# Cross attention on one core: TensorE's order within a step, with the split products in three blocks instead of five

## The chip, the cores and the metric

The kernel runs on one core of a Trainium2 chip, as one program. The metric is the device time of an execution in microseconds (us); the median of several runs is compared.

## What is computed

The reference is a decoder of two layers over `x` of shape (2, 512, 128), with a context `ctx` of 77 tokens per batch. Six blocks follow one another, each a residual on a layer norm of `x`: attention without softmax, cross attention with 8 heads, a routed feed-forward layer, causal attention with 8 heads, masked cross attention, and a second routed feed-forward layer. The change touches the second block:

```python
xn = _layernorm(x, gamma_media, beta_media)      # x is ctx here, 77 tokens
ln = _layernorm(latents, gamma_lat, beta_lat)    # latents is the normed x, 512 tokens
q = ln @ Wq + bq
kv = jnp.concatenate([xn, ln], axis=1) @ Wkv + bkv
...
sim = jnp.einsum('bhid,bhjd->bhij', q * DH ** -0.5, k)
attn = jax.nn.softmax(sim, axis=-1)
out = jnp.einsum('bhij,bhjd->bhid', attn, v)
return out.transpose(0, 2, 1, 3).reshape(b, -1, INNER) @ Wo + bo
```

So each of 16 pairs of batch and head has scores of 512 queries against 589 keys (512 of `x`, 77 of the context; the kernel pads to 592).

## The kernel before

Each engine's program is written out by hand, in order; semaphores alone tie the engines together. Nothing is reordered at run time: an engine that waits holds up all that stands behind it in its program.

The cross attention runs as 16 steps, `gh` = 0 to 15, batch 0 first. Step `gh` finishes head `gh` and prepares head `gh + 1`. These are the pieces of a step:

- **turn 0 to 4** (`x_turn_first` for 0 and 1, `x_turn` for the rest): TensorE transposes the probabilities of head `gh` by chunks of 128 keys (chunk 4: the 77 context tokens), four transposes a chunk, as plain fp32 products with the identity `consts`. ScalarE copies the result out of PSUM rounded to fp32r (`x_turned_hi`, tile `pT_hi`: the **high half**); VectorE takes the rest (`x_turned_lo`, `pT_lo`: the **low half**).
- **weigh 0 to 4** (`x_weigh`): three split products per chunk, high by high, low by high and high by low, of the turned probabilities with the tokens, into bank `X_U`. A weigh needs both halves of its chunk.
- **scores 0 to 3** (`scores`): a tile of 128 queries of head `gh + 1` against all 592 keys, two banks by three split products of 296 columns. Tiles alternate between two pairs of banks (`X_S`), so scores 2 wait for exp 0 of the same head, and scores 3 for exp 1. VectorE takes the negative maximum of a tile (`max_scores`), ScalarE the exponential with its sum (`exp_scores`, **exp 0 to 3**; the sum is read by a second short instruction), VectorE the reciprocal (`reciprocals`), GpSimd multiplies (`normalise`). The first turn of the next step needs the first three tiles normalised for its first six transposes, and the fourth for the last two.
- **queries** (`x_queries`): three split products of 512 columns for head `gh + 2`, into a bank of scores 2, so they wait for exp 2.
- **project** (`project`): four plain fp32 products (eight passes) of head `gh - 1`'s result with its output weights. They need `uT`, ScalarE's copy of bank `X_U`, which follows the last weigh of the step before.

Split products work on fp32r tiles; transposes and project work on fp32. "Block" is a run of split products with no fp32 product in it. `X_LATE` places work of other stages into single steps: on TensorE behind scores 0 and project, on VectorE and ScalarE behind the halves of chunks 0 and 1. VectorE's order in a step is: low 0, low 1, late work, maximum 0 and 1, low 2, reciprocal 0, maximum 2, reciprocal 1, low 3, maximum 3, reciprocal 2, low 4, reciprocal 3, the low half of the queries. ScalarE's is: `uT`, high 0, high 1, late work, exp 0, high 2, exp 1, high 3, high 4, exp 2, exp 3, queries.

TensorE's order in a step begins at line 1607: first turn; scores 0; project; late work; weigh 0; turn 2; scores 1; weigh 1; turn 3; scores 2; turn 4; scores 3; weigh 2; queries; weigh 3; weigh 4. Its split products stand in five blocks: scores 0; weigh 0; scores 1 and weigh 1; scores 2; scores 3 to weigh 4.

Of the kernel before, what the change touches and what calls it, by code (L numbers as in the profile page):

```python
# [92 lines left out]
X_FILL = [[("hidden", 0)], [("hidden", 1)], [("chunk", 0)], [("chunk", 1)], [("chunk", 2)]]  # L93
# [24 lines left out]
def follow(do, items):  # L118

    for name, *args in items:  # L120
        if name in do:
            do[name](*args)


def build(nc, t):

    ctx = ExitStack()
    with ctx:
# [195 lines left out]
        def v_index(kind, b):  # L324
            return (0 if kind == "X" else B) + b
# [291 lines left out]
        def _(act):  # L617
# [32 lines left out]
            def f_gelu(n):  # L650
                if n >= F_CHUNKS:
                    return
                b, k = F_UNITS[n // NM]
                m = n % NM
                if k is None:
                    bias = col("F_b1m", 1, m)
                else:
                    if m == 0:
                        act.wait_ge(f_ld[b][k], 4 * 16)
                    bias = F_b1e[b][k][:, m:m + 1]  # L660
                gelu(n, bank[F_H[n % 2]], ACT.Gelu_apprx_tanh, bias)
# [27 lines left out]
            def m_gates_piece(b):  # L689
# [3 lines left out]
            do = {"turnx": turnx, "tokens": tokens, "F_gate": f_gate, "hidden": f_gelu, "chunk": lambda n: f_gelu(n + 2),  # L693
                  "E_q": e_q_piece, "E_exp": e_exp_piece, "E_t": e_t_piece,
                  "M_lang": m_lang, "M_best": m_best, "M_gates": m_gates_piece}
# [37 lines left out]
            def exp_scores(gh, j):  # L733

                hd, i = Head(gh), ORDER[j]
                act.wait_ge(max_ready, gh * NT + j + 1)
                if gh >= 2:
                    act.wait_ge(t_mm, Head(gh - 1).c0)
                if hd.kind == "X":
                    src = psum[:, X_S[j % 2][0]:X_S[j % 2][1] + 1, 0:SX // 2]  # L740
                    dst = probs[hd.p][:, i, :].rearrange("p (a n) -> p a n", a=2)
                else:
                    src, dst = bank[D_S[j % 2]][:, 0:hd.keys(i)], probs[hd.p][:, i, 0:hd.keys(i)]
                a.activation(dst, src, ACT.Exp, bias=neg_max[:, hd.p, i:i + 1],  # L744
                             accum_out=sums[:, hd.p, i:i + 1]).then_inc(exp_done, 1)

            def x_turned_hi(gh, k):
                hd = Head(gh)
                act.wait_ge(t_mm, hd.c0 + k + 1)
                if gh:  # L750
                    act.wait_ge(v_mm, Head(gh - 1).c0 + k + 1)
                n = C if k == NT else P
                a.copy(pT_hi[k][0:n, :], bank[X_T[k % 2]][0:n, :]).then_inc(pT_hi_s, 1)  # L753
# [29 lines left out]
            for gh in range(HEADS):  # L783
                more = gh + 1 < HEADS
                if gh:
                    weighted(gh - 1)
                x_turned_hi(gh, 0)
                x_turned_hi(gh, 1)
                follow(do, X_LATE.get(gh, []))
                exp_scores(gh + 1, 0) if more else follow(do, X_FILL[0])  # L790
                x_turned_hi(gh, 2)
                exp_scores(gh + 1, 1) if more else follow(do, X_FILL[1])
                x_turned_hi(gh, 3)
                x_turned_hi(gh, 4)
                exp_scores(gh + 1, 2) if more else follow(do, X_FILL[2])
                exp_scores(gh + 1, 3) if more else follow(do, X_FILL[3])
                if gh + 2 < HEADS:
                    x_query_hi(gh + 2)
# [7 lines left out]
            for gh in range(HEADS, 2 * HEADS):  # L806
                more = gh + 1 < 2 * HEADS
# [467 lines left out]
        def _(pe):  # L1275
# [107 lines left out]
            def m_b2(b):  # L1383

                pe.wait_ge(m_gT, b + 1)
                for i in range(NT):
# [3 lines left out]
            do = {"turnx": turnx, "keys": keys, "tokens": tokens, "F_gate": f_gate, "hidden": f_hidden, "chunk": f_chunk,  # L1390
                  "E_q": e_q_piece, "E_s": e_s_piece, "E_t": e_t_piece, "E_o": e_o_piece,
                  "values": values_of, "M_router": m_router, "M_gates": m_gates_piece, "M_b2": m_b2}
# [24 lines left out]
            def scores(gh, j):  # L1417
                hd, i = Head(gh), ORDER[j]
                n = gh * NT + j
                if hd.h == 0 and j == 0:  # L1420
                    pe.wait_ge(keys_ready, v_index(hd.kind, hd.b) + 1)
                if n >= 2:
                    pe.wait_ge(exp_done, n - 1)
                pe.wait_ge(q_ready, gh + 1)
                w, b = slice(i * P, (i + 1) * P), hd.b
                if hd.kind == "X":
                    for half in range(2):
                        r = slice(half * SX // 2, (half + 1) * SX // 2)
                        last = mm3(bank[X_S[j % 2][half]][:, 0:SX // 2], q_hi[hd.p][:, w], q_lo[hd.p][:, w],
                                   k_hi[b][:, r], k_lo[b][:, r])  # L1430
                else:
                    if n == NT * HEADS + 1:
                        pe.wait_ge(d_v_ready, 1)
                    dst, n = bank[D_S[j % 2]], hd.keys(i)
                    mm3(dst[:, 0:n], q_hi[hd.p][:, w], q_lo[hd.p][:, w], k_hi[b][:, 0:n], k_lo[b][:, 0:n], True, False)
                    last = mm(dst[:, n - P:n], ident_bf[:], causal_bf[:], False, True)
                last.then_inc(s_mm, 1)
# [19 lines left out]
            def x_turn(gh, k):  # L1457
                pe.wait_ge(pT_lo_s, Head(gh).c0 + k - 1)
                for i in range(NT):
                    last = x_turn_tile(gh, k, i)  # L1460
                last.then_inc(t_mm, 1)

            def x_weigh(gh, k):
                hd = Head(gh)
                n, l_hi, l_lo = P, tok_hi[hd.b][:, k % NT, :], tok_lo[hd.b][:, k % NT, :]
                if k == NT:
                    n, l_hi, l_lo = C, c_hi[:, hd.b, :], c_lo[:, hd.b, :]
                if k == 0:
                    if hd.h == 0:
                        pe.wait_ge(tok_ready, hd.b + 1)  # L1470
                        pe.wait_ge(c_tok_ready, 1)
                    if gh:
                        pe.wait_ge(u_ready, gh)
                pe.wait_ge(pT_hi_s, hd.c0 + k + 1)
                mm(bank[X_U], l_hi, pT_hi[k][0:n, :], k == 0, False)
                mm(bank[X_U], l_lo, pT_hi[k][0:n, :], False, False)
                pe.wait_ge(pT_lo_s, hd.c0 + k + 1)
                mm(bank[X_U], l_hi, pT_lo[k][0:n, :], False, k == NT).then_inc(v_mm, 1)
# [23 lines left out]
            def project(gh):  # L1502

                hd = Head(gh)
                bk, w = (X_W, X_V) if hd.kind == "X" else (D_W_BANK, D_Wo)
                pe.wait_ge(u_ready, gh + 1)
                if hd.h == 0 and hd.b:
                    pe.wait_ge(x_written[0], W_OF[hd.kind][1])
                for i in range(NT):
                    last = mm(tile_of(bk, i), uT[hd.p][:, i * P:(i + 1) * P], w[:, hd.h, :], hd.h == 0 and i == 0,  # L1510
                              hd.h == H - 1)
                last.then_inc(o_mm, 1)
# [94 lines left out]
            for gh in range(HEADS):  # L1607
                more = gh + 1 < HEADS
                x_turn_first(gh)
                scores(gh + 1, 0) if more else follow(do, X_FILL[0])  # L1610
                if gh:
                    project(gh - 1)
                follow(do, X_LATE.get(gh, []))
                if gh == 1:
                    pe.wait_ge(ln_xT, ln_index("X", 1) + 1)
                elif gh == 2:
                    pe.wait_ge(tok_ready, 2)
                elif gh == 11:
                    pe.wait_ge(ln_xT, ln_index("F", 0) + 1)
                elif gh == 12:  # L1620
                    pe.wait_ge(f_pick, 1)
                x_weigh(gh, 0)
                x_turn(gh, 2)
                scores(gh + 1, 1) if more else follow(do, X_FILL[1])
                x_weigh(gh, 1)
                x_turn(gh, 3)
                scores(gh + 1, 2) if more else follow(do, X_FILL[2])
                x_turn(gh, 4)
                scores(gh + 1, 3) if more else follow(do, X_FILL[3])
                x_weigh(gh, 2)  # L1630
                if gh + 2 < HEADS:
                    x_queries(gh + 2)
                x_weigh(gh, 3)
                x_weigh(gh, 4)
# [37 lines left out]
            for gh in range(HEADS, 2 * HEADS):  # L1672
                more = gh + 1 < 2 * HEADS
# [105 lines left out]
```

## Time and profile before

| what | us |
| --- | --- |
| median of 3 runs | 539.72 (538.0 to 540.29) |
| the profiled execution | 538.13 |
| its span, first to last instruction | 536.1 |
| TensorE busy in the span | 491.8 |
| VectorE, ScalarE, GpSimd busy | 305.1, 278.6, 192.4 |

The times of single instructions come from the one profiled execution; a term worked out from them is first a term against its 538.13 us. Ends of TensorE's products are modelled in the profile, so the starts of its instructions are the safer numbers, and the distance from one start to the next is what a product costs in its place.

### The profile page before, as it was taken

How to read it: one execution, taken by the hardware profiler on the slowest of the kernel's cores; microseconds unless marked ns; L12 is line 12 of the kernel's file. 1: busy time of each engine (PE TensorE's matmuls, PEld its weight loads, DVE VectorE, ACT ScalarE, POOL GpSimd, SP SyncE). 2: the span in 40 equal slices, each digit the busy share in tenths (PEclk: the TensorE clock that was granted, in tenths of full speed). 3: DMA queues.
4: the chain of work that ended last, by engine and by line, in shares of the span. 5: the costliest groups of instructions: out<-in, count | busy, mean ns of one | idle time of the engine just before them, and what ended most of it. 6: DMA issues, size and time to landing. Idle time of an engine off the chain costs nothing.

```text
span 536.1 us, 8979 instructions
## 1 busy us (share of the span) xinstructions
PE 491.8 (92%) x3156; PEld 417.7 (78%) x3156; DVE 305.1 (57%) x852; ACT 278.6 (52%) x592; POOL 192.4 (36%) x290
## 2 busy tenths in 40 slices
PE   4986898999999999998899999999998999889997
PEld 2875677888888888787787676777767788879996
DVE  5457767777778677823636655575677223431211
ACT  2123665657665656565445554546555355564442
POOL 3224333433343234531526766576674001000000
PEclk9988999999999999999999999999999999999999
DMA  8900000000000002001700000000000000000000
GB/s 240 285 2 0 1 2 0 2 1 1 1 1 2 1 17 73 0 1 49 199 1 2 20 21 1 21 21 21 0 21 1 1 1 2 0 1 21 0 2 21
DMA packets 17441, 14.17 MB, mean 26 GB/s; under 512 B 2899, under 2 KB 14325, under 8 KB 17397
## 3 DMA queue, kind: packets, MB, share of 16 engines
q1 hardware_dynamic: 17397, 13.60, 9.1%
q8 instruction: 26, 0.43, 0.3%
q14 instruction: 18, 0.15, 0.1%
HBM read 13.07 MB, written 0.52 MB: 25 GB/s over the span
## 4 chain that ended last, share of the span: by engine, by line
PE 66%; DVE 14%; POOL 7%; ACT 6%; issue 4%; DMA 1%; SPq 0%; POOLq 0%; DVEq 0%; ACTq 0%
PE psum L1277 57%; PE psum L1442 6%; POOL q_lo L480 3%; DVE neg_max L1053 3%; PE psum L1488 2%; DVE pT_lo L1074 2%; POOL probs L487 2%; DVE xhat L853 2%; ACT q_hi L759 1%; PE psum L1291 1%; ACT pT_hi L753 1%; DMA A_wqkvT<-A_wqkvT_dram 1%; ACT probs L744 1%; DVE bn L842 1%; POOL rstd L441 1%
## 5 line engine op out<-in xcount | busy, mean ns | idle before, releaser
L744 ACT ACTIVATE probs<-psum,neg_max 128x592 f32<-128x592 f32 (+4 forms) x128 | 82.2, 642 | 94.5 <-DVE neg_max L1053 94.3
L487 POOL TENSOR_SCALAR probs<-probs,rdenom 128x589 f32<-128x589 f32 (+4 forms) x128 | 82.2, 647 | 129.7 <-DVE rdenom L1068 129.2
L1053 DVE TENSOR_REDUCE neg_max<-psum 128x1 f32<-128x592 f32 (+4 forms) x128 | 79.9, 626 | 39.4 <-PE psum L1277 39.2
L1277 PE MATMUL psum<-k_hi,q_hi 128*128 128x296 f32 (+1 forms) x192 | 71.2, 371 | 3.6 <-DVE q_lo L1036 2.1
L1277 PEld LDWEIGHTS psum<-M_w,h_full 128*128 128x128 f32 x512 | 66.7, 191 | 5.7
L648 ACT ACTIVATE h_full<-psum,M_b 128x512 f32<-128x512 f32 x64 | 43.9, 687 | 52.0 <-PE psum L1277 51.3
L1277 PE MATMUL psum<-M_w,h_full 128*128 128x128 f32 x512 | 67.1, 274 | 0.0
L1074 DVE TENSOR_TENSOR pT_lo<-psum,pT_hi 128x512 fp32r<-128x512 f32 (+1 forms) x80 | 53.1, 680 | 24.0 <-ACT pT_hi L753 23.9
L1277 PE MATMUL psum<-z_hi,w_hi 128*128 128x512 f32 x120 | 58.5, 487 | 4.3 <-ACT probs L744 1.7
L1277 PE MATMUL psum<-k_hi,q_lo 128*128 128x296 f32 (+1 forms) x192 | 59.3, 309 | 0.0
L1277 PE MATMUL psum<-k_lo,q_hi 128*128 128x296 f32 (+1 forms) x192 | 59.3, 309 | 0.0
L753 ACT CAST pT_hi<-psum 128x512 fp32r<-128x512 f32 (+1 forms) x80 | 45.1, 584 | 11.3 <-PE psum L1442 11.3
L1277 PE MATMUL psum<-z_lo,w_hi 128*128 128x512 f32 x120 | 47.5, 396 | 0.9 <-DVE z_lo L863 0.9
L1277 PE MATMUL psum<-pT,values 128*128 128x128 f32 (+3 forms) x128 | 47.6, 454 | 0.8 <-DVE pT L1082 0.8
L1277 PE MATMUL psum<-z_hi,w_lo 128*128 128x512 f32 x120 | 47.4, 395 | 0.0
L1442 PE MATMUL psum<-consts,probs 128*128 128x128 f32 (+1 forms) x320 | 46.2, 274 | 1.2 <-POOL probs L487 0.5
L1260 DVE SCALAR_TENSOR_TENSOR x<-psum,gates,x 128x128 f32<-128x128 f32 x64 | 18.0, 344 | 51.2 <-PE psum L1277 51.2
L1442 PEld LDWEIGHTS psum<-consts,probs 128*128 128x128 f32 (+1 forms) x320 | 38.4, 142 | 9.6 <-DVE pT_lo L1074 1.8
L1277 PEld LDWEIGHTS psum<-k_hi,q_hi 128*128 128x128 f32 x192 | 36.8, 192 | 8.1 <-ACT probs L744 2.9
L1277 PEld LDWEIGHTS psum<-k_lo,q_hi 128*128 128x128 f32 x192 | 37.1, 193 | 2.5
L1277 PEld LDWEIGHTS psum<-k_hi,q_lo 128*128 128x128 f32 x192 | 36.8, 191 | 0.7
L1488 PEld LDWEIGHTS psum<-consts,probs 128*128 128x128 f32 x160 | 19.4, 141 | 18.2 <-POOL probs L487 12.7
(240 smaller groups left out, 926.4 us busy)
## 6 DMA issues: line engine op xcount, KB each, us to landing
M_w<-M_w_dram SPq DMA_DIRECT2D x8, 256.0 KB, 2.7
F_W1e<-F_W1e_dram SPq DMA_DIRECT2D x4, 256.0 KB, 2.9
F_W2e<-F_W2e_dram SPq DMA_DIRECT2D x4, 256.0 KB, 3.0
consts<-consts_dram SPq DMA_DIRECT2D x1, 524.5 KB, 5.6
x<-x_dram SPq DMA_DIRECT2D x2, 256.0 KB, 3.1
X_WqT<-X_WqT_dram SPq DMA_DIRECT2D x1, 512.0 KB, 6.7
X_WkT<-X_WkvT_dram SPq DMA_DIRECT2D x1, 512.0 KB, 7.9
X_WvT<-X_WkvT_dram SPq DMA_DIRECT2D x1, 512.0 KB, 6.7
```

The costliest lines, as they stand in the source:

```text
L480: g.tensor_tensor(q_lo[p][:], q_full[p][:], q_hi[p][:], ALU.subtract).then_inc(q_ready, 1)
L487: g.tensor_scalar(probs[hd.p][:, i, 0:n], probs[hd.p][:, i, 0:n], rdenom[:, hd.p, i:i + 1], 1.0, ALU.mult, ALU.mult).then_inc(probs_ready, 1)
L648: a.activation(h_full[g % 4][:], src, func, bias=bias).then_inc(h_gelu, 1)
L744: a.activation(dst, src, ACT.Exp, bias=neg_max[:, hd.p, i:i + 1], accum_out=sums[:, hd.p, i:i + 1]).then_inc(exp_done, 1)
L753: a.copy(pT_hi[k][0:n, :], bank[X_T[k % 2]][0:n, :]).then_inc(pT_hi_s, 1)
L853: last = v.tensor_scalar(xhat[b][:, i, :], x[b][:, i, :], mv[:, b, i, 0:1], rstd[:, b, i:i + 1], ALU.subtract, ALU.mult)
L1053: v.tensor_reduce(neg_max[:, hd.p, i:i + 1], scores, axes, ALU.max, negate=True).then_inc(max_ready, 1)
L1074: v.tensor_tensor(pT_lo[k][0:n, :], bank[X_T[k % 2]][0:n, :], pT_hi[k][0:n, :], ALU.subtract).then_inc(pT_lo_s, 1)
L1260: last = v.scalar_tensor_tensor(x[b][:, i, :], bank[M_Y[u % 2]][:, i * P:(i + 1) * P], gates[b][:, i, e:e + 1], x[b][:, i, :], ALU.mult, A ...
L1277: return nc.tensor.matmul(out, lhsT, rhs, start=start, stop=stop, skip_group_check=True)
L1442: return nc.tensor.transpose(bank[X_T[k % 2]][0:n, i * P:(i + 1) * P], probs[gh % 2][:, i, k * P:k * P + n], ident)
L1488: last = nc.tensor.transpose(bank[D_T[k % 2]][:, i * P:(i + 1) * P], probs[hd.p][:, i, c * P:(c + 1) * P], ident)
```

## The change

TensorE's order in a step becomes: first turn; project; scores 0; late work; weigh 0; scores 1; weigh 1; turn 2; turn 3; scores 2; scores 3; turn 4; weigh 2; queries; weigh 3; weigh 4. The split products now stand in three blocks: scores 0 to weigh 1; scores 2 and 3; weigh 2 to weigh 4. On ScalarE, exp 2 moves ahead of high 4. VectorE and GpSimd keep their order, and no instruction is added or taken away.

```diff
                 x_turned_hi(gh, 3)
+                exp_scores(gh + 1, 2) if more else follow(do, X_FILL[2])
                 x_turned_hi(gh, 4)
-                exp_scores(gh + 1, 2) if more else follow(do, X_FILL[2])
                 exp_scores(gh + 1, 3) if more else follow(do, X_FILL[3])
...
                 x_turn_first(gh)
-                scores(gh + 1, 0) if more else follow(do, X_FILL[0])
                 if gh:
                     project(gh - 1)
+                scores(gh + 1, 0) if more else follow(do, X_FILL[0])
                 follow(do, X_LATE.get(gh, []))
...
                 x_weigh(gh, 0)
-                x_turn(gh, 2)
                 scores(gh + 1, 1) if more else follow(do, X_FILL[1])
                 x_weigh(gh, 1)
+                x_turn(gh, 2)
                 x_turn(gh, 3)
                 scores(gh + 1, 2) if more else follow(do, X_FILL[2])
+                scores(gh + 1, 3) if more else follow(do, X_FILL[3])
                 x_turn(gh, 4)
-                scores(gh + 1, 3) if more else follow(do, X_FILL[3])
                 x_weigh(gh, 2)
```

How the instructions stand on TensorE, where turn 2 is taken from its place between weigh 0 (its last two products are the first two rows; the numbers are those of the buffers) and scores 1 (`k_hi`, `k_lo` are the keys' halves, `q_hi`, `q_lo` the queries'):

```order
 L1277 MATMUL psum<-pT_hi_80,tok_lo_76 128x512
 L1277 MATMUL psum<-pT_lo_85,tok_hi_74 128x512
-L1442 MATMUL psum<-consts,probs 128x128 x4
 L1277 MATMUL psum<-k_hi,q_hi 128x296
 L1277 MATMUL psum<-k_lo,q_hi 128x296
```

Scores 1 now follow weigh 0 at once, and the four transposes of turn 2 are gone from here.

The same program further on, behind weigh 1, whose last two products are the first two rows:

```order
 L1277 MATMUL psum<-pT_hi_81,tok_lo_76 128x512
 L1277 MATMUL psum<-pT_lo_86,tok_hi_74 128x512
-L1442 MATMUL psum<-consts,probs 128x128 x4
+L1442 MATMUL psum<-consts,probs 128x128 x8
+L1277 MATMUL psum<-k_hi,q_hi 128x296
+L1277 MATMUL psum<-k_lo,q_hi 128x296
```

Turn 2 stands here now, with turn 3 in one group of eight, and behind it a second score tile, scores 3, which moves ahead of turn 4.

On ScalarE, the end of a step, from exp 1 to the copy `uT` of the next step (`L744` is an exp, `L753` a high half, `L730` the queries):

```order
 L744 ACTIVATE probs,sums<-psum,neg_max 128x592
 L753 CAST pT_hi_83<-psum 128x512
-L753 CAST pT_hi_84<-psum 77x512
-L744 ACTIVATE probs,sums<-psum,neg_max 128x592 x2
+L744 ACTIVATE probs,sums<-psum,neg_max 128x592
+L753 CAST pT_hi_84<-psum 77x512
+L744 ACTIVATE probs,sums<-psum,neg_max 128x592
 L730 ACTIVATE q_hi<-psum,X_r 128x512
 L774 COPY uT<-psum 128x512
```

Exp 2 moves ahead of the high half of chunk 4; the high half of chunk 2 keeps its place ahead of exp 1.

## Rows read from the trace of the kernel before

**Rows 1.** The page: busy time of each engine, its share of the span, instructions.

```profile
PE 491.8 (92%) x3156; PEld 417.7 (78%) x3156; DVE 305.1 (57%) x852; ACT 278.6 (52%) x592; POOL 192.4 (36%) x290
```

**Rows 2.** Steps 1, 5 and 7: length, each engine's busy time, granted clock, DMA.

```profile
68.30:80.81 12.51, 11.40 (x75) 9.96 (x74) 7.78 (x19) 8.07 (x17) 3.86 (x7) 1.00 0.01 3
...
115.47:127.31 11.84, 11.17 (x72) 9.52 (x71) 9.61 (x25) 6.95 (x15) 3.90 (x7) 1.00 0.01 1
...
138.00:148.66 10.66, 10.66 (x72) 9.49 (x70) 7.77 (x19) 7.05 (x15) 3.86 (x7) 1.00 0.00 0
```

**Rows 3.** Timeline of TensorE (PE), step 7: start, duration, line, operation, count.

```profile
138.00 1.04 PE L1442 MATMUL psum<-consts,probs 128*128 128x128 f32 x8
...
138.79 0.38 PE L1277 MATMUL psum<-k_hi,q_hi 128*128 128x296 f32 x1
139.01 0.29 PE L1277 MATMUL psum<-k_lo,q_hi 128*128 128x296 f32 x1
...
139.68 1.05 PE L1277 MATMUL psum<-X_V,uT 128*128 128x128 f32 x8
...
140.49 0.47 PE L1277 MATMUL psum<-pT_hi,tok_hi 128*128 128x512 f32 x1
...
141.26 0.60 PE L1442 MATMUL psum<-consts,probs 128*128 128x128 f32 x4
...
141.62 0.38 PE L1277 MATMUL psum<-k_hi,q_hi 128*128 128x296 f32 x1
...
142.52 0.39 PE L1277 MATMUL psum<-pT_hi,tok_hi 128*128 128x512 f32 x1
...
143.21 0.60 PE L1442 MATMUL psum<-consts,probs 128*128 128x128 f32 x4
...
144.47 0.60 PE L1442 MATMUL psum<-consts,probs 128*77 128x128 f32 x4
...
146.48 0.50 PE L1277 MATMUL psum<-z_hi,w_hi 128*128 128x512 f32 x1
...
148.66 1.04 PE L1442 MATMUL psum<-consts,probs 128*128 128x128 f32 x8
...
149.45 0.38 PE L1277 MATMUL psum<-k_hi,q_hi 128*128 128x296 f32 x1
```

**Rows 4.** Timeline of VectorE (DVE), ScalarE (ACT) and GpSimd (POOL), step 7: idle in brackets.

```profile
139.58 1.29 DVE L1074 TENSOR_TENSOR pT_lo<-psum,pT_hi 128x512 fp32r<-128x512 f32 x2 [1.05 <-ACT pT_hi L753]
...
143.41 0.68 DVE L1074 TENSOR_TENSOR pT_lo<-psum,pT_hi 128x512 fp32r<-128x512 f32 x1
...
144.67 0.78 DVE L1053 TENSOR_REDUCE neg_max<-psum 128x1 f32<-128x592 f32 x1 [0.31 <-PE psum L1277]
...
145.10 0.58 ACT L753 CAST pT_hi<-psum 77x512 fp32r<-77x512 f32 x1 [0.25 <-PE psum L1442]
...
148.39 0.76 POOL L487 TENSOR_SCALAR probs<-probs,rdenom 128x589 f32<-128x589 f32 x1 [0.29 <-DVE rdenom L1068]
...
148.86 0.58 ACT L774 COPY uT<-psum 128x512 f32<-128x512 f32 x1 [0.43 <-PE psum L1277]
```

**Rows 5.** Timeline of all engines in step 5, from the sum's read of exp 0.

```profile
121.58 0.20 ACT L744 ACTIVATION_READ_ACCUMULATOR probs<-psum,neg_max 128x1 f32 x1
...
121.67 0.58 ACT L753 CAST pT_hi<-psum 128x512 fp32r<-128x512 f32 x1
...
121.83 0.41 PE L1277 MATMUL psum<-k_hi,q_hi 128*128 128x296 f32 x1 [0.54 <-ACT probs L744]
...
122.14 0.77 ACT L744 ACTIVATE probs<-psum,neg_max 128x592 f32<-128x592 f32 x1
...
122.28 0.69 DVE L1074 TENSOR_TENSOR pT_lo<-psum,pT_hi 128x512 fp32r<-128x512 f32 x1 [0.71 <-ACT pT_hi L753]
...
122.78 0.21 ACT L744 ACTIVATION_READ_ACCUMULATOR probs<-psum,neg_max 128x1 f32 x1
...
126.99 0.76 POOL L487 TENSOR_SCALAR probs<-probs,rdenom 128x589 f32<-128x589 f32 x1 [0.29 <-DVE rdenom L1068]
```

## Prediction

> **What bounds the kernel now.** I read the page's busy shares first, then the busy time step by step, then one plain step engine by engine, last a step in which VectorE is late. TensorE is busy for 92% of the span [rows 1]. The cross attention runs from 57.7 to 240.8 us in sixteen steps, one per head and batch. In five of them (4, 6, 7, 8, 13; 10.66 to 10.70 us, step 7 stands for them) TensorE is busy for as long as the step lasts, at a granted clock of 1.00, the upper level [rows 2]: the step is TensorE's own work, and the clock has nothing to give. In steps 1, 2, 11 and 12 (12.2 to 12.8 us; step 1 stands for them) TensorE idles for over a microsecond, 12.51 less 11.40 busy, ahead of the first weigh, for late work of other stages. In steps 3, 5, 9, 10 and 14 (10.97 to 11.84) VectorE is late; their mark is that the low half of chunk 2 idles before it and was released by ScalarE, five rows like the one at 122.28 [rows 5].
>
> The plain step hides a second limit just under the first. Call N the end of the last normalise on GpSimd: 148.39 + 0.76 = 149.15. The last two transposes of the first turn wait for it, and the next scores start at 149.45 [rows 3, 4], 0.30 behind N. In all plain steps N lies 0.4 to 0.5 behind the start of the first turn. So the chain on VectorE that leads to N is as long as TensorE's step, with no slack worth naming, and a cheaper order on TensorE alone would wait there.
>
> **The change: fewer changes of kind.** A block of split products starts slowly: the first of the scores takes 0.22 to the next (138.79 to 139.01), the rest 0.134 each, (139.68 - 139.01) / 5 [rows 3]. Gathering leaves three such starts of five, which looks like 2 x 0.085 = 0.17 per step. But the turns before a block pay it back: eight transposes and a score tile take 1.68 (138.00 to 139.68), four and a tile 1.26 (143.21 to 144.47), so four more cost 0.42, 0.105 each, while a group of four alone is followed after 0.36 (141.26 to 141.62), not 0.42. The next product starts 0.07 early and then runs 0.085 long. Turn 2, turn 3 and two score tiles cost 2 x 1.26 = 2.52 apart, and 1.68 + 6 x 0.134 = 2.48 together. I cost the gathering at -0.04 to 0 per joint; the far bound is -0.17 per step. The Trainium skill (TensorE: Matmul & The Clock Gate, section "LDWEIGHTS (loading the stationary operand)") gives a weight load as its columns over 1.2 in ns, some 107 ns for 128 columns. By that rule, as an estimate, a row of transposes is paced by weight loads and the order cannot shorten it; the trace agrees (0.105 each).
>
> **The queries' wait goes.** The queries wait for exp 2, which on ScalarE stands behind the high half of chunk 4. Their first product lasts 0.50 where others of 512 columns last 0.40 [rows 3]: 0.10, and a little idle. With exp 2 one place earlier it is ready before TensorE has turned chunk 4 and weighed chunk 2: -0.10 to -0.17 per step.
>
> **Turn 2 moves behind scores 1 and weigh 1: the costly part.** On ScalarE the high half of chunk 2 stays ahead of exp 1. Today turn 2 is done early and exp 1 waits for its maximum only; now both wait for turn 2, and scores 3, which stands two places nearer, needs exp 1, because two pairs of banks hold the scores. From the start of turn 2 I count: to the high half 0.63 (144.47 to 145.10), to exp 1 0.47 (121.67 to 122.14), to its sum's read 0.64, that read 0.21, to TensorE 0.05 (121.58 + 0.20 to 121.83) [rows 3 to 5]: 2.00. TensorE reaches scores 3 after turn 2, turn 3 and scores 2, 1.68. A new wait of 0.32, and 0.10 for a first product that starts after a wait: +0.42. Behind it stand chunk 4, the weighs and the queries, and whoever waits for them. TensorE's own step is then 10.66 - 0.17 + 0.42 = 10.91, or 10.98 with the smaller gain at the queries.
>
> The same move also lengthens the way to N. From N to turn 2 TensorE now runs: rest of the first turn 0.30 (0.38 if the project behind it does not start early), project 0.81 (139.68 to 140.49), scores 0 0.89 (138.79 to 139.68), weigh 0 0.69 (as 142.52 to 143.21), scores 1 0.80 (six products of 0.134), weigh 1 0.69 [rows 3]: 4.18 to 4.26. From turn 2 on: 0.63 to the high half, 0.61 to the low half (121.67 to 122.28), and then VectorE without a pause to N, 122.28 to 126.99 + 0.76, 5.47 [rows 5]. Sum 10.89 to 10.97. In the plain step of before VectorE had 0.31 of idle ahead of the third maximum [rows 4]; that goes. Both loops say about the same: 10.89 to 10.98 for 10.66, **+0.23 to +0.32 per plain step**, and I take 0.29.
>
> **Where it counts.** Steps 1, 2, 11 and 12 wait ahead of weigh 0, and run from there on as a plain step, with turn 2 as late: the same. Step 0 too. In steps 3, 5, 9, 10 and 14 the low half of chunk 2 is released by exp 0 and the high half behind it, as late as the new turn 2 would make it, so N does not move: 0. Step 15 has no scores left: 0. Ten steps x 0.29 = +2.9 us. What follows (residual, layer norm, routing) hangs on the last project and shifts whole.
>
> **Project ahead of scores 0.** The project needs uT from ScalarE, which starts 0.20 behind the first turn's start (148.66 to 148.86) and lasts 0.58 [rows 3, 4]; with 0.05 to TensorE, 0.83, where the project could start at 0.79. Scores 0 covered this, now only the first turn does. Cost 0.04 to 0.12 (with a slow first product) if the turn is not late by itself; with the loop over N it is, so I take 0. Scores 0 end 0.81 later, at 139.68 + 0.81 and what a last product outlasts its turn, 0.29 - 0.13: 140.65; VectorE is at the low halves of chunks 0 and 1 until 139.58 + 1.29 = 140.87 [rows 3, 4], so their maximum starts when it did.
>
> **Sum.** The profiled execution took 538.13 us (span 536.1); with +2.9 it is 541.0. The runs' median is 539.72, so the forecast on that scale is 542.6, or +0.54%. The bounds per step give +2.3 to +3.2; the runs themselves spread from 538.0 to 540.3, so I give this case 541.2 to 544.4.
>
> **The rivals.**
> Nearly no change: VectorE's way from the low half of chunk 2 to N is not 5.47 but shorter, since in step 5 it is taken with everything late at once. In the plain step it took 149.15 - 143.41 = 5.74 with the idle of 0.31 in it [rows 4], 5.43 without. If GpSimd and VectorE get out of each other's way and it falls to 5.3, and the wait of scores 3 is covered by slack further on, a step gains only 0.1: +1, 540.7. For it: TensorE's work itself does not grow. Chance 0.27.
>
> Faster: the 0.085 at a block's start is a true cost of changing kind, and exp 1 is ready when scores 3 comes. Then 0.17 + 0.17 per step fall away, in 15 steps 5 us: 534.7. It decides at exp 1: it must end within 1.63 of the start of turn 2, and the rows add up to 1.95. Against it stands also N, which allows nothing below 10.6. Chance 0.10.
>
> Slower than forecast: project waits for uT in each step, because TensorE reaches the turn earlier than N lets me think, 0.12 x 14 = 1.7 more, or the wait of scores 3 also hits the five late steps: in step 5 exp 1 ends 1.16 behind the start of scores 2 (122.78 + 0.21 to 121.83) [rows 5], where scores 2 take 0.9, so 0.26 + 0.10 each. The five late steps then add 5 x 0.36 = 1.8: 544.3 with the first alone, 546.1 with both. Chance 0.13.
>
> That the change does not do what it says: in steps 1, 2, 11 and 12 the late items stand between scores 0 and weigh 0 and keep a fourth block. As a block's start costs nothing in my sum, it moves nothing.
>
> **How the numbers follow.** Forecast 0.50, nearly no change 0.27, faster 0.10, slower than forecast 0.13. About 0.5% (2.7 us) is what a measurement of this kernel can tell from no change, and my forecast lies just on the far side of it: of its 0.50 I put 0.35 above 542.4 and 0.15 below. So slower 0.35 + 0.13 = 0.48, within 0.5% 0.27 + 0.15 = 0.42, faster 0.10. The range leaves out the faster case and the top of the slow one: 538.3 to 545.6.
>
> **What would show it.** In a plain step of the changed kernel: turn 2 and 3 as one group of eight; an idle of about 0.3 on TensorE ahead of scores 3, ended by ScalarE's exp; the queries' first product at 0.40; VectorE without idle from the low half of chunk 2 to the last reciprocal; a step of 10.9 to 11.0. The steps with late work on VectorE stay as long as they were. The forecast is wrong if scores 3 start without a wait, or if plain steps get below 10.6.

## The result

| | before | after |
| --- | --- | --- |
| median of 9 runs each, us | 538.68 (537.43 to 540.29) | 542.88 (540.48 to 545.07) |
| profiled execution, span, us | 538.13, 536.1 | 541.78, 539.8 |

The ratio is 1.008, 95% interval 1.0053 to 1.0107: the change makes the kernel slower, by more than the 0.5% that can be told from nothing. The forecast was 542.6 us, +0.54%.

The page of the changed kernel, busy time of each engine, answers to [rows 1]:

```profile
span 539.8 us, 8979 instructions
...
PE 493.7 (91%) x3156; PEld 420.5 (78%) x3156; DVE 306.5 (57%) x852; ACT 278.7 (52%) x592; POOL 192.6 (36%) x290
```

TensorE's busy time hardly moved while the span grew: TensorE waits more. Steps 1, 6 and 7 (length, each engine's busy time, granted clock, DMA), beside [rows 2]:

```profile
69.20:82.04 12.84, 11.56 (x75) 10.15 (x74) 7.96 (x19) 7.97 (x17) 3.85 (x7) 1.00 0.01 3
128.99:140.02 11.03, 10.86 (x71) 9.67 (x70) 7.97 (x19) 7.06 (x15) 3.92 (x7) 1.00 0.01 2
140.02:151.04 11.02, 10.84 (x72) 9.66 (x70) 7.98 (x19) 7.06 (x15) 3.90 (x7) 1.00 0.00 0
```

A plain step lasts 11.02 to 11.03 us, where it lasted 10.66 to 10.70, and TensorE now idles 0.18 of it by the modelled ends. The clock is 1.00 as before. The waits of TensorE from 57 us to the end of the stage name the idle; first the changed kernel (total, times, longest), then the same row of the kernel before:

```profile
PE psum L1277 <- ACT probs L744: 4.4, 14, 1.7
```

```profile
PE psum L1277 <- ACT probs L744: 0.9, 2, 0.5
```

One of the fourteen, the longest (1.7), lies ahead of the first step, and so does its counterpart before, just outside the window. Two more, in steps 5 and 14, stood there before. Eleven are new, one to a step, all ahead of scores 3 and of 0.17 to 0.18. Step 7 of the changed kernel, all engines, in order of time (PEld is a weight load), answers to [rows 3, 4]:

```profile
139.81 0.77 POOL L487 TENSOR_SCALAR probs<-probs,rdenom 128x589 f32<-128x589 f32 x1 [0.29 <-DVE rdenom L1068]
...
140.02 1.05 PE L1442 MATMUL psum<-consts,probs 128*128 128x128 f32 x8
140.22 0.59 ACT L774 COPY uT<-psum 128x512 f32<-128x512 f32 x1 [0.37 <-PE psum L1277]
...
140.86 0.97 PEld L1277 LDWEIGHTS psum<-X_V,uT 128*128 128x128 f32 x8
140.91 1.11 PE L1277 MATMUL psum<-X_V,uT 128*128 128x128 f32 x8
...
141.77 0.38 PE L1277 MATMUL psum<-k_hi,q_hi 128*128 128x296 f32 x1
...
144.86 1.04 PE L1442 MATMUL psum<-consts,probs 128*128 128x128 f32 x8
145.50 0.59 ACT L753 CAST pT_hi<-psum 128x512 fp32r<-128x512 f32 x1 [0.97 <-PE psum L1442]
...
145.65 0.38 PE L1277 MATMUL psum<-k_hi,q_hi 128*128 128x296 f32 x1
...
145.98 0.76 ACT L744 ACTIVATE probs<-psum,neg_max 128x592 f32<-128x592 f32 x1
...
146.11 0.69 DVE L1074 TENSOR_TENSOR pT_lo<-psum,pT_hi 128x512 fp32r<-128x512 f32 x1 [0.98 <-ACT pT_hi L753]
...
146.41 0.30 PE L1277 MATMUL psum<-k_hi,q_lo 128*128 128x296 f32 x1
146.63 0.20 ACT L744 ACTIVATION_READ_ACCUMULATOR probs<-psum,neg_max 128x1 f32 x1
...
146.88 0.41 PE L1277 MATMUL psum<-k_hi,q_hi 128*128 128x296 f32 x1 [0.18 <-ACT probs L744]
...
148.94 0.40 PE L1277 MATMUL psum<-z_hi,w_hi 128*128 128x512 f32 x1
...
150.83 0.76 POOL L487 TENSOR_SCALAR probs<-probs,rdenom 128x589 f32<-128x589 f32 x1 [0.30 <-DVE rdenom L1068]
```

Scores 3 start at 146.88, 0.47 behind the last product of scores 2, where 0.14 is the normal distance: a wait of 0.33, ended by the sum's read of exp 1 (146.63 + 0.20). The queries' first product is down from 0.50 to 0.40. VectorE starts the low half of chunk 2 after an idle of 0.98 that ScalarE ends.

Step by step, from one first turn to the next: steps 0, 1, 2, 4, 6, 7, 8, 11, 12 and 13 grew by 0.25 to 0.36 each, 3.26 together. The five with late work on VectorE changed by -0.12, -0.09, -0.09, +0.05 and +0.10 (steps 3, 5, 9, 10, 14), step 15 by 0.02. That makes +3.1 us in the stage. The two spans differ by 3.7: another 0.65 lies ahead of the first step, where the two programs do not differ, and the stages behind the cross attention took 0.1 less. The 0.65 is within the scatter: over the nine traces of this document, whose programs are the same up to there, the first step starts anywhere from 57.07 to 58.40 us.

### The profile page after: what moved, and what is told of

It reads as the page before. It is cut to its first block, busy times and chain, and to the rows that moved or that the text cites. A ratio compares the mean times of both kernels' runs of the same rounds, so it can differ in the third digit from the quotient of the medians.

```text
span 539.8 us, 8979 instructions
## 1 busy us (share of the span) xinstructions
PE 493.7 (91%) x3156; PEld 420.5 (78%) x3156; DVE 306.5 (57%) x852; ACT 278.7 (52%) x592; POOL 192.6 (36%) x290
## 4 chain that ended last, share of the span: by engine, by line
PE 66%; DVE 13%; ACT 7%; POOL 6%; issue 5%; DMA 1%; SPq 0%; POOLq 0%; DVEq 0%; ACTq 0%
PE psum L1277 57%; PE psum L1442 6%; ACT probs L744 3%; POOL q_lo L480 3%; DVE neg_max L1053 2%; PE psum L1488 2%; POOL probs L487 2%; DVE xhat L853 1%; ACT q_hi L759 1%; DMA A_wqkvT<-A_wqkvT_dram 1%; PE psum L1291 1%; DVE pT_lo L1074 1%; DVE bn L842 1%; POOL rstd L441 1%; DVE x L1260 1%
## 5 line engine op out<-in xcount | busy, mean ns | idle before, releaser
L744 ACT ACTIVATE probs<-psum,neg_max 128x592 f32<-128x592 f32 (+4 forms) x128 | 82.3, 643 | 91.9 <-DVE neg_max L1053 91.7
L1277 PE MATMUL psum<-z_hi,w_hi 128*128 128x512 f32 x120 | 57.0, 475 | 4.3 <-ACT probs L744 1.7
L753 ACT CAST pT_hi<-psum 128x512 fp32r<-128x512 f32 (+1 forms) x80 | 45.1, 585 | 19.0 <-PE psum L1442 19.0
L1442 PE MATMUL psum<-consts,probs 128*128 128x128 f32 (+1 forms) x320 | 43.6, 274 | 0.6 <-POOL probs L487 0.5
```

Source lines behind the costliest of these rows:

```text
L1277: return nc.tensor.matmul(out, lhsT, rhs, start=start, stop=stop, skip_group_check=True)
L1442: return nc.tensor.transpose(bank[X_T[k % 2]][0:n, i * P:(i + 1) * P], probs[gh % 2][:, i, k * P:k * P + n], ident)
```

## The experiments

The theory on trial: turn 2's new place makes the steps longer. On ScalarE the high half of chunk 2 and exp 1 follow it, on VectorE the low half and then a chain without a pause up to the last normalise; the gathering of products itself gains nothing. The rivals: the wait of scores 3 alone; project ahead of scores 0; and, on the other side, a true cost of each block's start.

| kernel | median, us | ratio to before, 95% interval | plain step, us |
| --- | --- | --- | --- |
| before | 538.6 to 538.7 | | 10.66 to 10.70 |
| after | 542.88 | 1.008 (1.0053 to 1.0107) | 11.02 to 11.03 |
| after, turn 2 put back | 538.31 | 0.9989 (0.9960 to 1.0018) | 10.63 to 10.67 |
| after, project put back | 541.09 | 1.0036 (1.0012 to 1.0061) | 10.93 to 10.97 |
| before, turn 2 alone moved | 543.12 | 1.0067 (1.0035 to 1.0098) | 11.04 to 11.08 |
| after, exp 1 ahead of high 2 | 549.16 | 1.0188 (1.0128 to 1.0247) | 11.36 to 11.40 |
| before, products in pairs (other stage) | 538.13 | 0.9992 (0.9970 to 1.0014) | |
| before, exp 2 ahead of high 4 | 537.38 | 0.9984 (0.9963 to 1.0005) | 10.60 to 10.66 |
| the same, scores 2 ahead of turn 3 | 536.56 | 0.9962 (0.9938 to 0.9986) | 10.50 to 10.54 |

Plain steps are steps 4, 6, 7, 8 and 13, from one first turn to the next, each in the one profiled execution of its kernel.

### Turn 2 put back

```diff
                 x_weigh(gh, 0)
+                x_turn(gh, 2)
                 scores(gh + 1, 1) if more else follow(do, X_FILL[1])
                 x_weigh(gh, 1)
-                x_turn(gh, 2)
                 x_turn(gh, 3)
```

> The changed kernel with one thing undone: turn 2 stands between weigh 0 and scores 1 again; project ahead of scores 0, scores 3 ahead of turn 4 and exp 2 ahead of the high half of chunk 4 stay. Everything is computed. Theory that turn 2's place is the whole cause: no wait at scores 3, plain steps back at 10.6 to 10.7 us, held there by the last normalise, the time within 0.3% of before. Rival, that project ahead of scores 0 or the pair of scores 2 and 3 costs something of its own: plain steps of 10.8 or more.

One move undone, and the loss is gone: 0.9989, plain steps of 10.63 to 10.67. Scores 2 and 3 still stand as a pair in this kernel, and the second follows the first at the normal distance; here the last product of scores 2 and the first of scores 3 in step 7:

```profile
144.47 0.30 PE L1277 MATMUL psum<-k_hi,q_lo 128*128 128x296 f32 x1
...
144.60 0.35 PE L1277 MATMUL psum<-k_hi,q_hi 128*128 128x296 f32 x1
```

Project still precedes scores 0. So neither of these costs anything that the time shows while turn 2 is early.

### Turn 2 alone moved

```diff
                 x_weigh(gh, 0)
-                x_turn(gh, 2)
                 scores(gh + 1, 1) if more else follow(do, X_FILL[1])
                 x_weigh(gh, 1)
+                x_turn(gh, 2)
                 x_turn(gh, 3)
```

> The kernel before with one part of the change: turn 2 behind scores 1 and weigh 1, directly ahead of turn 3. Scores 3 stay behind turn 4, so that they do not wait for exp 1 (it ends 1.95 us behind the start of turn 2, and TensorE reaches scores 3 at 1.97). Everything is computed. Theory of the loop over VectorE: plain steps of 10.95 to 11.1 us, as in the changed kernel, though scores 3 do not wait; turn 4 waits for the low half of chunk 2 by some 0.3. Rival, that the wait of scores 3 is what costs: plain steps of 10.7 or less.

The same move on the kernel before does all the harm by itself: plain steps of 11.04 to 11.08, ratio 1.0067. Scores 3 do not wait here (0.42 behind the start of turn 4, in their normal rhythm). Step 7 of it: the two turns, the low half of chunk 2, the last product of scores 2, turn 4, scores 3, then the last normalise, the next first turn and the scores behind it:

```profile
144.30 1.03 PE L1442 MATMUL psum<-consts,probs 128*128 128x128 f32 x8
...
145.55 0.69 DVE L1074 TENSOR_TENSOR pT_lo<-psum,pT_hi 128x512 fp32r<-128x512 f32 x1 [0.97 <-ACT pT_hi L753]
...
145.84 0.29 PE L1277 MATMUL psum<-k_hi,q_lo 128*128 128x296 f32 x1
...
146.29 0.66 PE L1442 MATMUL psum<-consts,probs 128*77 128x128 f32 x4 [0.16 <-DVE pT_lo L1074]
...
146.71 0.38 PE L1277 MATMUL psum<-k_hi,q_hi 128*128 128x296 f32 x1
...
150.25 0.76 POOL L487 TENSOR_SCALAR probs<-probs,rdenom 128x589 f32<-128x589 f32 x1 [0.29 <-DVE rdenom L1068]
...
150.56 1.04 PE L1442 MATMUL psum<-consts,probs 128*128 128x128 f32 x8
151.36 0.38 PE L1277 MATMUL psum<-k_hi,q_hi 128*128 128x296 f32 x1
```

The wait has another place: turn 4 needs the low half of chunk 2, which ends at 146.24. It starts 0.45 behind the last product of scores 2, 0.31 late. That wait, inside the step, is what makes it longer, and not the loop through the last normalise: that one ends at 151.01 (N of this step), 0.45 behind the start of the first turn, as in the kernel before (0.44 to 0.50), and the turn takes 0.79 to the scores, as before. So the plain steps of the expectation came, and turn 2's place is shown to be enough, but this run does not show that VectorE's chain up to N holds the step. The next one does.

### Exp 1 ahead of the high half of chunk 2

```diff
-                x_turned_hi(gh, 2)
                 exp_scores(gh + 1, 1) if more else follow(do, X_FILL[1])
+                x_turned_hi(gh, 2)
                 x_turned_hi(gh, 3)
                 exp_scores(gh + 1, 2) if more else follow(do, X_FILL[2])
```

> The changed kernel, and on ScalarE exp 1 ahead of the high half of chunk 2. Everything is computed. The wait of scores 3 for exp 1 (0.33 us per step in the changed kernel, whose plain steps last 11.02 to 11.03) goes under both theories: exp 1 then hangs on its maximum alone. Theory of the loop over VectorE: the high half of chunk 2 now waits for exp 1, some 0.4 later, the low half and all that VectorE does behind it move by as much, and the last normalise with it; the step gets longer, 11.3 to 11.5, and TensorE waits at the last two transposes of the first turn. Rival, that the wait of scores 3 alone made the change slower: plain steps fall to 10.5 to 10.7 and the time is that of before or under it.

This takes the wait at scores 3 away and makes the kernel slower by another 1%: plain steps of 11.36 to 11.40. A step of it, timeline:

```profile
148.12 1.03 PE L1442 MATMUL psum<-consts,probs 128*128 128x128 f32 x8
148.44 0.75 ACT L744 ACTIVATE probs<-psum,neg_max 128x592 f32<-128x592 f32 x1 [0.68 <-DVE neg_max L1053]
...
149.18 1.06 ACT L753 CAST pT_hi<-psum 128x512 fp32r<-128x512 f32 x2
...
149.66 0.30 PE L1277 MATMUL psum<-k_hi,q_lo 128*128 128x296 f32 x1
149.80 0.69 DVE L1074 TENSOR_TENSOR pT_lo<-psum,pT_hi 128x512 fp32r<-128x512 f32 x1 [1.39 <-ACT pT_hi L753]
149.80 0.30 PE L1277 MATMUL psum<-k_hi,q_hi 128*128 128x296 f32 x1
...
152.36 0.49 PE L1277 MATMUL psum<-z_hi,w_hi 128*128 128x512 f32 x1 [0.45 <-ACT probs L744]
...
154.49 0.76 POOL L487 TENSOR_SCALAR probs<-probs,rdenom 128x589 f32<-128x589 f32 x1 [0.30 <-DVE rdenom L1068]
```

Scores 3 follow scores 2 at once (149.66, 149.80). But the high half of chunk 2 comes 1.06 behind the start of turn 2 instead of 0.64, VectorE idles 1.39 ahead of the low half, and the last normalise ends at 155.25, 5.45 behind the low half's start, where the changed kernel has 5.48. The step grew by 0.36 for a delay of 0.42, so in the changed kernel the chain from the low half to N has hardly any slack, and the rival of the wait alone falls. That the wait at scores 3 costs nothing by itself is not shown, since this kernel takes it away and delays the low half at once. The run before showed that a wait inside the step is enough to make it long, this one that the chain up to N is: the last two transposes of the first turn now wait for it. The five late steps, which the change left alone, grow here too, by 0.6 to 0.9 over the changed kernel. One detail of the expectation was off: TensorE loses the time mostly at the queries (0.45, for exp 2, whose maximum stands behind the low half on VectorE) and only 0.14 more than the changed kernel inside the first turn (1.03 for 0.89 to project).

### Project put back

```diff
                 x_turn_first(gh)
+                scores(gh + 1, 0) if more else follow(do, X_FILL[0])
                 if gh:
                     project(gh - 1)
-                scores(gh + 1, 0) if more else follow(do, X_FILL[0])
```

> The changed kernel with one thing undone: scores 0 ahead of project again. Everything is computed. Theory that turn 2's place is the cause: plain steps stay at 10.95 to 11.1 us, since the way from the last normalise to turn 2 is the same in either order, but for some 0.08. Rival, that project waits for uT behind a first turn that no longer covers it: plain steps of 10.7 to 10.9.

Plain steps of 10.93 to 10.97: 0.05 to 0.09 less than after, at the lower edge of the theory's band. The ratios of the two overlap, so the time does not tell it, but the steps do. The trace fits the wait for `uT`: in the changed kernel's step above, project's weight load starts at 140.86, 0.05 behind the end of ScalarE's copy (140.22 + 0.59). That is a quarter of the loss at most. When turn 2 is early, no more than 0.05 of it is left in the mean: that is what the plain steps with turn 2 put back (10.63 to 10.67) last longer than those with exp 2 alone, further down (10.60 to 10.66).

### What a block's start costs

In the last stage TensorE alternates hidden chunks (three split products) and outputs (eight fp32 passes), and waits for no one. This kernel is the one before with the last 32 chunks taken in pairs, so that half of the starts go:

```diff
-            for n in range(NE * NM - 2, M_CHUNKS - 2):
-                m_chunk(n)
+            for n in range(NE * NM - 2, M_CHUNKS - 2, 2):
+                m_hidden(n + 2)
+                m_hidden(n + 3)
+                m_output(n)
+                m_output(n + 1)
```

> The kernel before, with the cost of a block's start measured where no one waits: in the last loop of the routed layer, TensorE takes its chunks in pairs (six split products of two hidden chunks, then sixteen fp32 passes of two outputs) in place of three and eight, three and eight; half of the starts of blocks go. Everything is computed. Today a chunk takes 1.59 to 1.60 us there (501.61 to 503.21), its first product 0.085 longer than the others. Theory that the early start behind fp32 passes pays for the slow first product: a pair takes 3.16 to 3.20 us, two chunks of today, and the time stays. Rival, that a change of kind costs 0.08: a pair takes 3.11 or less, sixteen pairs 1.3 us less.

Two pairs of it, timeline of TensorE:

```profile
500.96 0.48 PE L1277 MATMUL psum<-z_hi,w_hi 128*128 128x512 f32 x1
...
501.74 0.39 PE L1277 MATMUL psum<-z_hi,w_hi 128*128 128x512 f32 x1
...
502.43 1.95 PE L1277 MATMUL psum<-M_w,h_full 128*128 128x128 f32 x16
504.13 0.48 PE L1277 MATMUL psum<-z_hi,w_hi 128*128 128x512 f32 x1
...
505.60 1.95 PE L1277 MATMUL psum<-M_w,h_full 128*128 128x128 f32 x16
507.30 0.48 PE L1277 MATMUL psum<-z_hi,w_hi 128*128 128x512 f32 x1
```

A pair takes 3.17 (500.96 to 504.13 and 504.13 to 507.30; 3.18 in the first pairs), two chunks of before 3.18 to 3.20. The second hidden chunk of a pair starts fast (0.39 for 0.48), and the sixteen passes take 1.70, 0.106 each, where eight took 0.81. A start costs 0.01 to 0.02, not 0.085, and the time stays (0.9992). The gain that gathering seems to promise is a way of reading the rows: what the first product lasts longer, the passes ahead of it lasted shorter.

### Exp 2 alone, and scores 2 ahead of turn 3

The first of two kernels takes only ScalarE's part of the change:

```diff
+                exp_scores(gh + 1, 2) if more else follow(do, X_FILL[2])
                 x_turned_hi(gh, 4)
-                exp_scores(gh + 1, 2) if more else follow(do, X_FILL[2])
```

> The kernel before with only ScalarE's part of the change: exp 2 ahead of the high half of chunk 4. Everything is computed. The queries' wait goes, 0.17 us per step on TensorE. Theory that the last normalise has no slack: TensorE now waits for it inside the first turn, plain steps last 10.58 to 10.68 against 10.66 to 10.70, and the time moves by under 0.2%. Rival, that TensorE's own work alone sets the plain step: 10.48 to 10.53, and 1.5 to 2.5 us less in all.

Plain steps of 10.60 to 10.66 from first turn to first turn; from project to project, which is steadier, 10.61 to 10.62 for 10.67 to 10.69, some 0.07 less. The time cannot be told from before. The run does not settle what it was for. The first turn is 0.03 to 0.05 longer than in the kernel before (0.08 to 0.09 in steps 4 and 6), so TensorE does wait a little for the last normalise. But most of the saving is missing elsewhere, at the queries in step 7:

```profile
145.89 0.48 PE L1277 MATMUL psum<-z_hi,w_hi 128*128 128x512 f32 x1
...
146.21 0.40 PE L1277 MATMUL psum<-z_hi,w_lo 128*128 128x512 f32 x1
```

Their first product still takes 0.32 to the next, where 0.23 is normal, since exp 2 is ready only just in time. Its maximum waits for scores 2.

The second kernel adds TensorE's side: scores 2 one place earlier.

```diff
                 x_weigh(gh, 1)
+                scores(gh + 1, 2) if more else follow(do, X_FILL[2])
                 x_turn(gh, 3)
-                scores(gh + 1, 2) if more else follow(do, X_FILL[2])
                 x_turn(gh, 4)
```

> The kernel before, with exp 2 ahead of the high half of chunk 4 on ScalarE, and on TensorE scores 2 ahead of turn 3 (so turns 3 and 4 stand together, ahead of scores 3; four blocks). Turn 2 stays early. Everything is computed. Theory of the loop over VectorE: scores 2 end 0.36 earlier, the third maximum fills VectorE's idle of 0.31, the last normalise comes 0.3 earlier and TensorE's saving at the queries is kept: plain steps of 10.45 to 10.55, 1 to 2 us less than before in all; the five steps with late work on VectorE stay. Rival, that the order of scores and turns gives nothing once exp 2 is early: plain steps as in the run with that alone.

Plain steps of 10.50 to 10.54, and the ratio 0.9962 (0.9938 to 0.9986): faster than before, if by less than the 0.5% set as the bound. From the run with exp 2 alone (0.9963 to 1.0005) the time does not tell it, the steps do. A step of it, VectorE from the low half of chunk 2 to the third maximum, answers to the idle of 0.31 in [rows 4]:

```profile
153.57 0.69 DVE L1074 TENSOR_TENSOR pT_lo<-psum,pT_hi 128x512 fp32r<-128x512 f32 x1
...
154.18 0.15 DVE L1064 SCALAR_TENSOR_TENSOR denom<-probs,sums 128x1 f32<-128x1 f32 x1
154.36 0.16 DVE L1068 RECIPROCAL rdenom<-denom 128x1 f32<-128x1 f32 x1
154.44 0.76 DVE L1053 TENSOR_REDUCE neg_max<-psum 128x1 f32<-128x592 f32 x1
```

The idle is gone, the queries start at their normal pace, and the first turn is back at 0.79. Here TensorE's own work is the whole step, with four blocks, not three. It also shows how far a busy share reaches: in the kernel before TensorE counted as busy for all of a plain step's 10.66 [rows 2], and the same products take 10.50 to 10.54 here. The modelled ends had covered some 0.15 of waiting. The five steps with late work (10.89 to 11.75) lose 0.08 to 0.10 each, where the expectation had them stay.

## Why the prediction was right

The direction and the cause held, and the size nearly. By its own steps:

**Gathering costs and gains nothing.** Right: 0.01 to 0.02 per start by the run in pairs. In the changed kernel turns 2 and 3 take 0.79 to scores 2, as the first turn's eight did in [rows 3].

**The queries' wait goes.** Right: 0.40 for 0.50. By itself it was worth 0.07 and not 0.10 to 0.17, as the run with exp 2 alone shows, but in the changed kernel the loss elsewhere leaves exp 2 more time.

**N without slack.** Nearly right. Where N ends 0.44 to 0.50 behind the start of the first turn (before, and with turn 2 alone moved), the turn takes 0.79; where it ends at 0.57 to 0.58 (most steps with exp 2 alone), 0.82 to 0.83. So the kernel before had about 0.05 to 0.1 to spare there.

**Turn 2.** Right, and nearly to the hundredth. From the start of turn 2: high half 0.64 (forecast 0.63), exp 1 0.48 behind it (0.47), scores 3 at 2.02 (2.00), the wait 0.33 (0.32), the low half 0.61 behind the high half (0.61), from there to the end of the last normalise 5.48 (5.47). Most of these terms came from a late step of the kernel before [rows 5], in which the same pieces stand in the same order with nothing to wait for, so that they could carry over.

**N to turn 2.** From 139.81 + 0.77 = 140.58 to 144.86 is 4.28, against 4.18 to 4.26. The excess is in project: 0.86 from its start to scores 0, where [rows 3] gave 0.81, and 0.33 ahead of it. This is the term that was taken as 0, project ahead of scores 0. Its bound was 0.04 to 0.12, and the run with project put back measures 0.05 to 0.09. The argument that a late N would hide `uT` was wrong: N ends at 140.58 and lets the last two transposes go, `uT` ends at 140.81, about when the last of them starts, and project's weight load follows only then (140.86), so that its first pass takes 0.17 to the next, where the others take 0.11.

**The sum.** A plain step was to grow by 0.23 to 0.32, I took 0.29, and it grew by 0.34 to 0.36, a little over the upper bound, by about the term for project. The steps that wait ahead of weigh 0 grew as much (0.31 to 0.33), as said; the five late ones stayed within 0.12, as said. +3.1 us in the trace against +2.9. The medians differ by 4.2, the fastest runs by 3.05; the interval of the ratio, 2.9 to 5.8 us, holds 3.1 near its lower end. What the runs show beyond the stage's 3.1 is not explained here, and the interval does not demand an explanation. That the forecast of 542.6 lies only 0.3 from the median is in part luck: it was added to 539.72, a median of three runs, where nine gave 538.68, and the difference in medians came out larger than the sum. Nor does the narrow range of 541.2 to 544.4 follow from the bounds named beside it, which would give 538.0 + 2.3 = 540.3 to 540.3 + 3.2 = 543.5.

**The rivals.** Nearly no change fell: the way from the low half to N did not shrink below 5.45. Faster fell with the pairs, and with exp 1, which ended 1.97 behind the start of turn 2 and not within 1.63. Project waiting for `uT` is real, at 0.05 to 0.09 in place of 0.12. The wait of scores 3 in the five late steps cost nothing: what the new order spends there it saves at turn 4, which in those steps came 0.37 to 0.43 behind the last product of scores 2 before, for the low half, and now follows scores 3 at the normal 0.13 to 0.14.

## What to carry to other kernels

A slow first product of a kind is no cost until the group ahead of it has been measured together with it; compare whole groups, from start to start. Moving a piece later on the busiest engine moves everything that hangs on it on the others, and an engine that is busy for three quarters of a step can still have its chain at the limit: count the loop through all engines, once around, before counting what the busiest one saves. For the terms of a wait that the kernel does not have yet, look for a step of the same kernel in which the same pieces are late for another reason.

## What the runs showed of the hardware

One thing I had not reckoned with: VectorE's short instruction for the denominator (L1064) takes 0.15 us, or 0.21 to 0.34, and the longer ones all stand beside a normalise on GpSimd. Step 7 of the changed kernel, the first denominator, the second, and the normalise beside the second:

```profile
146.72 0.15 DVE L1064 SCALAR_TENSOR_TENSOR denom<-probs,sums 128x1 f32<-128x1 f32 x1
...
147.17 0.77 POOL L487 TENSOR_SCALAR probs<-probs,rdenom 128x589 f32<-128x589 f32 x1 [5.69 <-DVE rdenom L1068]
...
147.66 0.28 DVE L1064 SCALAR_TENSOR_TENSOR denom<-probs,sums 128x1 f32<-128x1 f32 x1
```

Both end at 147.94. It is so throughout the changed kernel: of its 64 denominators 32 run beside a normalise, and each of these is longer than 0.2 and ends within 0.01 of it; the other 32 take 0.15. The low half and the maximum run beside a normalise without such a stretch (0.67 and 0.76 as a mean, 0.69 and 0.77 without one); the denominator reads two operands from SBUF, they read PSUM and at most one from SBUF. The Trainium skill (GPSIMD Engine Reference, section "1. Specifications") says that GpSimd shares its SBUF interfaces with VectorE, with contention for VectorE's instructions that have two SBUF inputs; the trace agrees, at 0.06 to 0.13 us a time in a plain step, on the chain that leads to N. That the shared interface is the cause was not tried.
